# The 320 leftover edges of a scatter-add: two per partition on 128 partitions, and 64 more, in place of five per partition on 64

## The diff under test

The leftover edges are laid out as 128 partitions with two edges each (rows 0 to 255), and a third column with one edge on each of the first 64 partitions (rows 256 to 319). The rows and the node numbers are each loaded by two DMAs in place of one, and the semaphores are waited for at 32 in place of 16. TensorE makes three products, two over 128 partitions and one over 64, in place of five over 64. VectorE clears `rest_node` first, and copies the node numbers in two pieces; the 0/1 table is 128 x 3 x 32 in place of 64 x 5 x 32. The steps, their loads and all other work are as they were.

```diff
-    rest_run = rest // HALF
+    rest_even, rest_more = rest // P, rest % P
+    rest_run = rest_even + 1
...
-    edge_rest = edge_attr[0:rest, :].rearrange("(p r) f -> p (r f)", r=rest_run)
+    edge_rest = edge_attr[0:P * rest_even, :].rearrange("(p r) f -> p (r f)", r=rest_even)
+    edge_more = edge_attr[P * rest_even:rest, :]
...
-    dst_rest = dst[0:rest].rearrange("(p r) -> p r", r=rest_run)
+    dst_rest = dst[0:P * rest_even].rearrange("(p r) -> p r", r=rest_even)
+    dst_more = dst[P * rest_even:rest].rearrange("(p r) -> p r", r=1)
...
-        rest_slot = sb("rest_slot", [HALF, rest_run * feats])
+        rest_slot = sb("rest_slot", [P, rest_run * feats])
...
-        rest_hot = sb("rest_hot", [HALF, rest_run, SPAN])
+        rest_hot = sb("rest_hot", [P, rest_run, SPAN])
...
+        def rest_parts(r):
+            return P if r < rest_even else rest_more
...
-            act.dma_start(rest_int[:, :], dst_rest).then_inc(rest_ids_in, 16)
-            act.dma_start(rest_slot[:, :], edge_rest).then_inc(rest_in, 16)
+            act.dma_start(rest_int[:, 0:rest_even], dst_rest).then_inc(rest_ids_in, 16)
+            act.dma_start(rest_int[0:rest_more, rest_even:rest_run], dst_more).then_inc(rest_ids_in, 16)
+            act.dma_start(rest_slot[:, 0:rest_even * feats], edge_rest).then_inc(rest_in, 16)
+            act.dma_start(rest_slot[0:rest_more, rest_even * feats:rest_run * feats], edge_more).then_inc(rest_in, 16)
             load_x(0)
             act.dma_start(first_int[:, :, :], dst_first).then_inc(first_in, 16)
             act.wait_ge(u_turned, 1)
...
-            V.memset(rest_bad[:, :, :], 0.0)
+            V.memset(rest_node[:, :], 0.0)
...
-            dve.wait_ge(rest_ids_in, 16)
-            then(V.tensor_copy(rest_node[:, :], rest_int[:, :]))
-            V.tensor_tensor(rest_hot[:, :, :], rest_node[:, :].unsqueeze(2).broadcast_to([HALF, rest_run, SPAN]),
-                            iota[0:HALF, 0:SPAN].unsqueeze(1).broadcast_to([HALF, rest_run, SPAN]), ALU.is_equal).then_inc(rest_hot_made, 1)
+            dve.wait_ge(rest_ids_in, 32)
+            V.tensor_copy(rest_node[:, 0:rest_even], rest_int[:, 0:rest_even])
+            then(V.tensor_copy(rest_node[0:rest_more, rest_even:rest_run], rest_int[0:rest_more, rest_even:rest_run]))
+            V.tensor_tensor(rest_hot[:, :, :], rest_node[:, :].unsqueeze(2).broadcast_to([P, rest_run, SPAN]),
+                            iota[:, 0:SPAN].unsqueeze(1).broadcast_to([P, rest_run, SPAN]), ALU.is_equal).then_inc(rest_hot_made, 1)
...
-                pe.wait_ge(rest_in, 16)
+                pe.wait_ge(rest_in, 32)
                 pe.wait_ge(rest_hot_made, 1)
                 for r in range(rest_run):
-                    done = T.matmul(hid_ps[:, 0:SPAN], rest_slot[:, r * feats:(r + 1) * feats], rest_hot[:, r, :], start=(r == 0), stop=(r == rest_run - 1))
+                    done = T.matmul(hid_ps[:, 0:SPAN], rest_slot[0:rest_parts(r), r * feats:(r + 1) * feats], rest_hot[0:rest_parts(r), r, :], start=(r == 0), stop=(r == rest_run - 1))
                 done.then_inc(rest_done, 1)
```

More of the change, by code:

```diff
@@ L66, in residual_gnn_layer @@
     width = max(nodes + COLS, chunks * BLOCK)
-    assert feats == P and GROUPS * (steps - 1) == P and TURNS == RUN // 2 and rest == HALF * rest_run and 0 < rest
+    assert feats == P and GROUPS * (steps - 1) == P and TURNS == RUN // 2 and 0 < rest_more and 0 < rest_even
     assert steps == laps * LAP and DENSE_LAP + 1 < laps - 2
@@ L117, in residual_gnn_layer @@
         span_row = sb("span_row", [P, 1])
-        rest_int = sb("rest_int", [HALF, rest_run], I32)
-        rest_node = sb("rest_node", [HALF, rest_run])
-        rest_hot = sb("rest_hot", [HALF, rest_run, SPAN])
+        rest_int = sb("rest_int", [P, rest_run], I32)
+        rest_node = sb("rest_node", [P, rest_run])
+        rest_hot = sb("rest_hot", [P, rest_run, SPAN])
         low = sb("low", [P, SHARE * HALVES])
@@ L128, in residual_gnn_layer @@
         first_bad_count = sb("first_bad_count", [P, 1])
-        rest_bad = sb("rest_bad", [HALF, 2, rest_run])
-        rest_bad_count = sb("rest_bad_count", [HALF, 1])
+        rest_bad = sb("rest_bad", [P, 2, rest_run])
+        rest_bad_count = sb("rest_bad_count", [P, 1])
         late = sb("late", [1, laps, LAP])
@@ L752, in general @@
                 dve.wait_ge(agg_zero, 2)
-                V.tensor_copy(rest_node[:, :], rest_int[:, :]).then_inc(g_added, 1)
+                V.memset(stats[:, 0, 0:1], 0.0).then_inc(g_added, 1)
                 hot_n = hot[0][:, :, :].rearrange("p c j -> p (c j)")[:, 0:BLOCK]
@@ L772, in general @@
                         dve.wait_ge(g_hot_used, made + (steps * RUNS + k + 1))
-                        V.tensor_scalar(hot_n[0:HALF, :], iota[0:HALF, :], rest_node[:, k:k + 1], None, ALU.is_equal).then_inc(g_hot_made, 1)
+                        V.tensor_scalar(hot_n[0:rest_parts(k), :], iota[0:rest_parts(k), :], rest_node[0:rest_parts(k), k:k + 1], None, ALU.is_equal).then_inc(g_hot_made, 1)
                     add_sum(made + (steps * RUNS + rest_run + 1), c * (steps + 1) + (steps + 2))
@@ L911, in dense_lap @@
                             T.matmul(bad_ps, first_bad_count[:, :], ones[:, 0:1], start=False, stop=False)
-                            T.matmul(bad_ps, rest_bad_count[:, :], ones[0:HALF, 0:1], start=False, stop=True).then_inc(bad_summed, 1)
+                            T.matmul(bad_ps, rest_bad_count[:, :], ones[:, 0:1], start=False, stop=True).then_inc(bad_summed, 1)
                         with pe.If(lap < final):
@@ L1000, in general @@
                         pe.wait_ge(g_hot_made, made + (steps * RUNS + k + 1))
-                        T.matmul(hid_ps[:, 0:BLOCK], rest_slot[:, k * feats:(k + 1) * feats], hot_n[0:HALF, :],
+                        T.matmul(hid_ps[:, 0:BLOCK], rest_slot[0:rest_parts(k), k * feats:(k + 1) * feats], hot_n[0:rest_parts(k), :],
                                  start=(k == 0), stop=(k == rest_run - 1)).then_inc(g_hot_used, 1)
```

## The program it belongs to

```python
agg = jax.ops.segment_sum(edge_attr, dst, num_segments=6250)       # 6250 x 128
h = jnp.concatenate([x, agg, u[0] repeated], axis=1)               # 128 + 128 + 64 features
h = jax.nn.relu(h @ W1 + b1) @ W2 + b2
out = layernorm(x + h)                                             # over the 128 features, no scale
```

## Where the time went without the edit

| | |
|---|---|
| median of 3 runs | 278.71 us (277.7 to 279.08) |
| the profiled execution | 279.02 us, span 277.3 us |
| granted TensorE clock, mean | 0.961 of full speed |
| busy: TensorE products / VectorE / ScalarE / GpSimd | 215.6 / 168.1 / 51.3 / 41.5 us |
| DMA | 110.06 MB in 30,623 packets, mean 397 GB/s over the span |
| queue of SyncE (edges, stores) and of ScalarE (the rest) | 96.0% and 4.1% of 16 DMA engines' span |
| load of the leftover edges' rows / nodes | 160 KB / 1.2 KB, 8.8 / 8.2 us from issue to landing |

### Profiler output for the unedited kernel

How to read it: one execution, slowest core, us unless ns; L and a number is a source line. 1 busy time by engine, 2 the same in 40 slices (tenths; PEclk the granted TensorE clock), 3 DMA queues, 4 the chain that set the end, 5 groups by cost and what they waited for, 6 DMA issues and landing times.

```text
span 277.3 us, 15287 instructions
## 1 busy us (share of the span) xinstructions
PE 215.6 (78%) x6763; PEld 171.2 (62%) x6763; DVE 168.1 (61%) x425; ACT 51.3 (19%) x100; POOL 41.5 (15%) x49
## 2 busy tenths in 40 slices
PE   0997599987776786796877599895897996867872
PEld 0895487856655665575556368674776675655751
DVE  7932475793774665665772526959938768464542
ACT  0511022311211210220210211322022122121210
POOL 6400020030210300400400300300304012030020
PEclk9999989999999999999995979999599999999998
DMA  7999999999999999999999999999999999999994
GB/s 248 351 386 400 401 398 400 401 401 402 402 399 402 402 400 401 402 400 412 417 412 409 416 414 418 414 417 416 417 415 418 414 419 414 409 423 410 420 399 175
DMA packets 30623, 110.06 MB, mean 397 GB/s; under 512 B 1976, under 2 KB 3150, under 8 KB 30606
## 3 DMA queue, kind: packets, MB, share of 16 engines
q1 hardware_dynamic: 27508, 105.83, 96.0%
q10 hardware_dynamic: 3098, 4.00, 4.1%
HBM read 106.63 MB, written 3.20 MB: 396 GB/s over the span
## 4 chain that ended last, share of the span: by engine, by line
PE 56%; DMA 18%; issue 15%; DVE 7%; POOL 1%; ACT 1%; DVEq 0%; POOLq 0%; ACTq 0%
PE rows_ps L810 30%; DMA slots<-in_edge_attr 18%; PE cols_ps L822 14%; PE hid_ps L854 3%; PE hid_ps L836 3%; PE hid_ps L845 2%; PE hid_ps L830 1%; ACT rows L418 1%; PE hid_ps L938 1%; DVE first_of_pair L540 1%; POOL rstd L382 1%; DVE dst_local L550 1%; DVE high L650 1%; DVE lowest L651 1%; DVE stats L630 1%
## 5 line engine op out<-in xcount | busy, mean ns | idle before, releaser
L810 PE MATMUL rows_ps<-slots,hot 64*32 64x128 f32 x6240 | 113.4, 287 | 34.3 <-issue 28.9
L810 PEld LDWEIGHTS rows_ps<-slots,hot 64*32 64x32 f32 x6240 | 94.4, 111 | 51.5 <-issue 49.6
L608 DVE TENSOR_TENSOR agg_t<-agg_t,cols_ps 128x128 f32 (+1 forms) x65 | 21.6, 332 | 94.8 <-PE cols_ps L822 94.7
L822 PE MATMUL cols_ps<-row_hot,rows 128*128 128x128 f32 (+1 forms) x260 | 56.8, 343 | 13.9 <-ACT rows L418 6.3
L582 DVE TENSOR_TENSOR hot<-edge_node,iota 128x768 f32<-128x768 f32 x65 | 61.9, 952 | 2.1 <-issue 1.8
L822 PEld LDWEIGHTS cols_ps<-row_hot,rows 128*128 128x128 f32 x260 | 41.2, 200 | 28.3 <-issue 15.1
L418 ACT ACTIVATE rows<-rows_ps 128x256 f32<-128x256 f32 x65 | 25.0, 384 | 179.4 <-PE rows_ps L810 175.4
L382 POOL TENSOR_TENSOR rstd<-var_eps,minus_half 128x4 f32<-128x4 f32 (+1 forms) x13 | 16.6, 1276 | 201.9 <-DVE var_eps L639 201.9
L598 DVE TENSOR_TENSOR row_hot<-row_node,iota 128x256 f32<-128x256 f32 (+1 forms) x65 | 38.5, 592 | 0.0
L373 POOL TENSOR_TENSOR z<-x_rows,b_all 128x512 f32<-128x512 f32 (+1 forms) x13 | 17.2, 1323 | 28.0 <-PE hid_ps L830 27.9
L645 DVE TENSOR_SCALAR z<-z,moments,rstd (+1 forms) x49 | 17.4, 412 | 1.1 <-POOL rstd L382 1.0
(11 more groups left out here) (111 smaller groups left out, 65.6 us busy)
## 6 DMA issues: line engine op xcount, KB each, us to landing
slots<-in_edge_attr SPq DMA_DIRECT2D x65, 1536.0 KB, 17.3
x_rows<-in_x ACTq DMA_DIRECT2D x11, 256.0 KB
out<-z SPq DMA_DIRECT2D x11, 256.0 KB
dst_int<-in_dst SPq DMA_DIRECT2D x1, 384.0 KB, 3.8
dst_int<-in_dst ACTq DMA_DIRECT2D x1, 384.0 KB, 4.7
x_rows<-in_x ACTq DMA_DIRECT2D x1, 192.0 KB
out<-z SPq DMA_DIRECT2D x1, 192.0 KB
rest_slot<-in_edge_attr ACTq DMA_DIRECT2D x1, 160.0 KB, 8.8
```

Source lines behind the costliest of these rows:

```text
L608: V.tensor_tensor(cols, cols, cols_ps[:, 0:n], ALU.add).then_inc(added, 1)
L810: done = T.matmul(rows_ps[i][c * SPAN:(c + 1) * SPAN, h, 0:feats], hot[j][part, c * RUN + r, :], slots[part, j, c, r * feats:(r + 1) * fea ...
L822: done = T.matmul(cols_ps[:, 0:n], rows[i][:, h, :], row_hot[j][:, h, 0:n], start=(h == 0), stop=(h == HALVES - 1))
```

## Measured

New time over old: 0.9979, so close to no change.

The changed kernel takes 278.13 us (277.31 to 278.55, 22 runs) beside 278.67 us of the kernel before (22 runs): ratio 0.9979, 95% interval 0.9970 to 0.9988. That is 0.54 us faster; the interval leaves out 1, though the single runs of the two kernels overlap. The profiled execution took 278.17 us, its span is 276.3 us.

The account below looks back on a forecast made before the run. The prediction took transfers to bound the kernel: 278.7 us, plus 0.4 for the loads' smaller pieces, minus 0 for TensorE's saved time, gave 279.1 us, range 277.8 to 280.4.

Parts of the forecast that it names:

- TensorE's saved time: Leftover-edge products: two of five go, 0.91 of 2.27 us, but TensorE then waits longer, so the gain ends at nothing.
- the transfers bound the kernel: From 25 to 250 us: the 16 DMA engines are busy throughout, share 1.02 to 1.03, moving 400 to 416 GB/s.
- TensorE's first two waits: TensorE's waits of 1.52 us at 24.91 and 2.83 us at 29.93, expected to grow by 0.91 us.
- the two more issues on ScalarE's queue: Issues of about 0.47 and 0.61 us delay the first x block and ScalarE's first copies by 1.1 us, hidden under waits.
- the load's term: Leftover-edge loads, same bytes in more and smaller pieces: a loss of 0.3 to 0.5 us, entered as 0.4.
- the small pieces: Small loads landing from 10 to 16 us, at 337 GB/s against 400 later: 0.95 us of transfer time lost to all together.

## Afterwards

### Why the time fell by 0.2% where no gain was forecast

**The main cause.** The kernel is bound by its transfers, and the old load of the leftover edges, 64 packets of 2,560 bytes to partitions 0 to 63, slowed every other transfer while it landed: from 11 to 14 us the core moved 297 GB/s, and the packets of the steps took 183 ns in place of 126. The new load goes to all 128 partitions but for 32 KB; the same stretch moves 379 GB/s. That is 246 KB more in 3 us, 0.6 us at 400 GB/s, and the time fell from 278.67 to 278.13 us (ratio 0.9979, interval 0.9970 to 0.9988). The experiments had the kernel before beside them at 279.0 us. With the old load moved to partitions 32 to 95, and nothing else but what that needs, the kernel took 278.09 us (0.9968), and in the same form on 0 to 63, 278.99 us (0.9998); the five products took 1.23 us in both. With packets of the old length on 128 partitions and the old products it kept a gain (0.9984) although it moved 160 KB more. With the products cut but the loads as before it had none that can be told (0.9993, interval 0.9983 to 1.0003). With the changed loads and the two products put back it kept the whole gain (0.9977), but its products took only 1.35 us in the execution profiled. So TensorE's saved time is not the cause. The 32 KB that the new load still puts on partitions 0 to 63 go with a small dip of their own: from 14.5 to 16 us the steps' packets took 135 ns, and 127 to 128 ns with the old-length packets on 32 to 95 or on all 128.

**Right: the transfers bound the kernel, and TensorE's saved time ends at nothing that can be told.** The prediction gave this saving no worth in the sum. It had sized it at 0.91 us, two fifths of the 2.27 us of the five products; three products took 1.55 us, so it was 0.72. With the products alone cut, TensorE's lead of 0.97 us at the second step was gone by the step at 57 us, which in the kernel before had waited for a load. The place is not shown: the saving was to lengthen TensorE's first two waits, of 1.52 us near 25 us and of 2.83 us near 30 us, and with the products alone cut these were 0.84 and 2.06 us, shorter and not longer. What sets them stays open.

**Right: the two more issues on ScalarE's queue do not show.** They were to push ScalarE's first copies back by 1.1 us, hidden by TensorE's waits. ScalarE's first copy of node numbers began at 9.75 us in place of 9.03, 0.7 us later, and yet TensorE's first step began at 12.36 us, not after the 12.49 of the kernel before.

**Wrong: the sign of the load's term, which is what decided.** The prediction saw the dip, 337 GB/s from 10 to 16 us, and put its 0.95 us down to the small pieces that land there; from that it took a loss of 0.3 to 0.5 us for a change that makes more and smaller pieces, and so forecast 279.1 us, slightly slower. The time went the other way. The packets, one by one, say the opposite. At the rates of the undisturbed stretches, packets of up to 20 bytes take 9 ns, of 1,024 bytes 46 to 48, of 512 bytes 27 and, where they went to 128 partitions, of 2,560 bytes 107. The node numbers have 128 packets more: 128 x 9 ns over 16 engines is 0.07 us. The rows are 128 x 47 + 64 x 27 ns, 7.7 us, in place of 64 x 107, 6.8 us: over 16 engines 0.06 us more. So the smaller pieces were worth some 0.13 us, a third of what was put on them, and the dip was not theirs: in it the packets of 3,072 bytes were stretched too, by 57 ns each. The term should have been a gain: between the load on 32 to 95 and on 0 to 63 lie 396 - 298 GB/s over 3 us, 294 KB or 0.7 us at 400 GB/s, and less 0.13 this estimate leaves the 0.6 us of the main cause. That the measured time lies inside the stated range all the same, 277.8 to 280.4 us, is owed to its width and not to this mechanism.

The miss was to charge a stretch's whole deficit to what looked unusual in it. The small pieces were many; the load that did harm was the ordinary one beside them, with long packets. One look at the time of single packets by size, in and out of the dip, would have shown that all of them were slow while the 2,560-byte ones were under way, 11.1 to 14.0 us, and that from 14.5 us on those of 3,072 bytes were back at 126 to 128.

**What explains the partitions.** The Trainium skill, page SBUF — State Buffer, section "Door 1: The DMA port swizzle", says that partitions 0 to 63 reach only 8 of the 16 ports by which transfers enter SBUF, and that bit 6 of the partition's number picks which half. The pair of runs agrees: 64 partitions on one side of that bit, 0 to 63, gave 298 GB/s from 11 to 14 us, and 64 that straddle it, 32 to 95, gave 396. That the steps' transfers wait at such ports is argued from this rule; no run here sees a port.

**What stays open.** The depth of the dip. If each half of the partitions could take 200 GB/s, half of the 400 GB/s of the undisturbed stretch, the mix from 11.5 to 13.5 us (0.12 MB to the lower half, and half of the other 0.43 MB) would have gone at some 330 GB/s, an estimate from the packet counts; in the kernel before it went at 278. With the 64 partitions loaded in packets of 1,024 and 512 bytes the dip from 11 to 14 us was 340 GB/s in place of 297. Why longer packets to the crowded half cost more than their share was not tried, and neither was a load to partitions 64 to 127.

### What to carry to other kernels

In a kernel that is bound by transfers, look at the destination of every small load too: 160 KB to partitions 0 to 63 cost 0.5 to 0.9 us here beside 110 MB, because it slowed the others as well as itself. Spread such a load over 128 partitions, or if 64 are wanted, over partitions 32 to 95, where the same packets left the steps' at 127 ns. Where a stretch's rate falls, compare the time of packets of one size in and out of it before charging the loss to the number of packets.

### What the hardware showed that was not expected

- A load to partitions 0 to 63 slows transfers that have nothing to do with it: packets of 3,072 bytes, spread over all 128, took 183 to 188 ns from 11.5 to 13.5 us in the three kernels with 2,560-byte packets on partitions 0 to 63, and 126 ns from 20 us on. The same packets on partitions 32 to 95 left them at 127 ns.
- Very small packets are cheap each while many transfers are under way: those of 4 to 20 bytes took 9 ns of a DMA engine outside the dip, beside 126 ns for 3,072 bytes.
- A granted clock of 1.00 in the rows of the first 23 us is not to be taken as the full clock. In the changed kernel the row from 16 to 25 us has 1.00, but its trace has no clock record before 23.7 us, and a step's 96 products took 2.74 us at 18.39 us and 1.52 us at 27.12: the first is the lower of TensorE's two levels (1.2 GHz), as it is the pace of the run with the two products put back where its records have half the clock (81 products in 2.33 us at 23.47 us). That run's row has 0.65, from records of full clock up to 18.7 us and of half from there to 25.5; so TensorE ran faster there at first, 1.24 us for 61 products, and slower at the end. The ratios are the same to within the interval (0.9977 and 0.9979).

The rows from 16 to 25 us of the changed kernel and then of that run, with the clock in the last column but two, and the later step of the changed kernel:

```profile
16.00:25.00 9.00, 8.74 (x194) 7.12 (x194) 2.40 (x8) 0.72 (x3) 0.00 (x0) 1.00 1.04 396
```

```profile
16.00:25.00 9.00, 7.99 (x178) 6.29 (x185) 2.12 (x8) 0.86 (x4) 0.00 (x0) 0.65 1.04 395
```

```profile
27.12 1.52 PE rows_ps L823 x96
```
